# Edge-set loads issued by ScalarE instead of SyncE in a graph-transformer kernel

### What is the reference?

```python
xn = _layernorm(x, axis=-1)
# L0_gnn: the edges give the places of the weights
row, col = (edge_index[0], edge_index[1])       # src, dst
W = jnp.zeros((OUTDIM, INDIM)).at[row, col].add(nnz_weight)
gnn = xn @ W.T + bias
# L0_mix
q, k, v = split_heads(xn @ Wq), split_heads(xn @ Wk), split_heads(xn @ Wv)
q, k = jax.nn.elu(q) + 1.0, jax.nn.elu(k) + 1.0
kv = jnp.einsum('bhnd,bhne->bhde', k, v)
...
x = x + gnn + mix
x = x + _L0_ffn_ref(_layernorm(x, axis=-1)[None], L0_ffn_rhs)[0]
...
```

### What does the change do?

SyncE now issues only the loads of tokens and items, the items as soon as a slot of `raw` is free. ScalarE issues the set loads: the first two in tile 5 of the token loop, each later one ahead of its work on the tile where `SET_AT` places the set before it, after a wait for the set that held the buffer. Five VectorE operations of `place_edges` and the wait for their data move to the start of VectorE's program, ahead of the layer norm.

```diff
@@ sync
                     load_item(2)
                     load_x(8)
                     load_x(9)
-                    load_item(3)
-                    sp.wait_ge(keys_out, 16)
-                    for n in range(2):
-                        ed.load_set(sp, n)
-                    load_item(4)
-                    load_item(5)
-                    for i in range(4):
-                        for tile in range(0 if i else TT, 2 * TT):
-                            if tile % TT in (1, 4):
-                                n = 2 * (2 * i + tile // TT) + 4 + (tile % TT > 1)
-                                if n < 18:
-                                    load_item(n)
-                            if (i, tile) in SET_AT:
-                                n = SET_AT.index((i, tile))
-                                if 1 <= n and n + 1 < SETS:
-                                    sp.wait_ge(set_done, n)
-                                    ed.load_set(sp, n + 1)
+                    for n in range(3, 18):
+                        load_item(n)
@@ scalar
                         if j == 4:
                             take_root(2)
+                        if j == 5:
+                            act.wait_ge(keys_out, 16)
+                            for n in range(2):
+                                ed.load_set(act, n)
                         if j >= 2:
                             k_feature(0, j - 2)
...
+                    def next_set(i, tile):
+
+                        if (i, tile) in SET_AT:
+                            n = SET_AT.index((i, tile))
+                            if 1 <= n and n + 1 < SETS:
+                                act.wait_ge(set_done, n)
+                                ed.load_set(act, n + 1)
...
                             if i:
+                                next_set(i, j)
                                 cast_item(2 * i, j)
                                 k_feature(i, j)
                         for j in range(TT):
+                            next_set(i, TT + j)
                             cast_item(2 * i + 1, j)
@@ vector
                                              ALU.mult, ALU.add).then_inc(keyed, 1)
+                    dve.wait_ge(edges_in, 48)
+                    dve.tensor_copy(srcf, src_i)
+                    dve.tensor_copy(dstf, dst_i)
+                    link(dve.tensor_scalar(high_i, src_i, 5, None, ALU.logical_shift_right))
+                    link(dve.tensor_copy(highf, high_i))
+                    link(dve.scalar_tensor_tensor(lowf, highf, -32.0, srcf, ALU.mult, ALU.add))
...
                     def place_edges():
-                        dve.wait_ge(edges_in, 48)
-                        dve.tensor_copy(srcf, src_i)
-                        dve.tensor_copy(dstf, dst_i)
-                        link(dve.tensor_scalar(high_i, src_i, 5, None, ALU.logical_shift_right))
-                        link(dve.tensor_copy(highf, high_i))
-                        link(dve.scalar_tensor_tensor(lowf, highf, -32.0, srcf, ALU.mult, ALU.add))
```

### Where does the old version spend its time?

How to read it: one execution, slowest core, us unless ns; L and a number is a source line. 1 busy time by engine, 2 the same in 40 slices (tenths; PEclk the granted TensorE clock), 3 DMA queues, 4 the chain that set the end, 5 groups by cost and what they waited for, 6 DMA issues and landing times. The chain is left out here.

```text
span 2660.5 us, 32172 instructions
## 1 busy us (share of the span) xinstructions
PE 2195.7 (83%) x12453; PEld 1941.0 (73%) x12453; DVE 1084.3 (41%) x1466; ACT 544.2 (20%) x878; POOL 1272.0 (48%) x724
## 2 busy tenths in 40 slices
PE   4989879687765364799999999997698984799997
PEld 4989868577765254799976666663698984789897
DVE  7676757621316783411135555554503104111111
ACT  4212223310101011100033434333101012122221
POOL 2177878432544156566468888887223100111121
PEclk9999989789887586799999999997799975899999
DMA  6654566597451011332157777776612149487963
GB/s 226 247 109 106 104 168 142 89 107 156 82 108 17 9 40 40 121 80 60 34 166 232 229 233 235 229 236 206 249 42 91 60 135 376 131 282 254 316 210 55
DMA packets 251220, 399.92 MB, mean 150 GB/s; under 512 B 145607, under 2 KB 169950, under 8 KB 244706
## 3 DMA queue, kind: packets, MB, share of 16 engines
q1 hardware_dynamic: 78252, 271.62, 28.9%
q0 software_dynamic: 148512, 58.56, 15.0%
q10 hardware_dynamic: 24342, 68.19, 8.5%
HBM read 248.06 MB, written 149.54 MB: 149 GB/s over the span
## 5 line engine op out<-in xcount | busy, mean ns | idle before, releaser
L76 PE MATMUL ps<-rh,wh 128*128 128x418 f32 x1344 | 502.2, 374 | 113.0 <-DVE rl L1341 57.3
L77 PE MATMUL ps<-rl,wh 128*128 128x418 f32 x1344 | 480.6, 358 | 0.0
L78 PE MATMUL ps<-rh,wl 128*128 128x418 f32 x1344 | 479.6, 357 | 0.0
L218 POOL DMA_INDIRECT cnt_flat<-edge_counts x160 | 325.0, 2031 | 227.2 <-DMA cnt_flat<-edge_counts 190.3
L210 POOL DMA_INDIRECT w_flat<-edge_weights x160 | 335.6, 2097 | 198.4 <-DMA w_flat<-edge_weights 106.4
L76 PE MATMUL ps<-wh,rh 128*128 128x256 f32 x1280 | 369.5, 289 | 47.5 <-DVE xres L813 21.7
L76 PEld LDWEIGHTS ps<-rh,wh 128*128 128x128 f32 x1344 | 258.2, 192 | 168.8 <-issue 106.9
L77 PE MATMUL ps<-wl,rh 128*128 128x256 f32 x1280 | 366.9, 287 | 0.0
L78 PE MATMUL ps<-wh,rl 128*128 128x256 f32 x1280 | 366.5, 286 | 0.0
L76 PEld LDWEIGHTS ps<-wh,rh 128*128 128x128 f32 x1280 | 248.2, 194 | 50.7 <-DVE xres L813 23.4
L77 PEld LDWEIGHTS ps<-rl,wh 128*128 128x128 f32 x1344 | 259.6, 193 | 7.0 <-issue 3.4
(11 more groups left out here) (328 smaller groups left out, 3476.1 us busy)
## 6 DMA issues: line engine op xcount, KB each, us to landing
raw<-moe SPq DMA_DIRECT2D x64, 512.0 KB, 5.2
moe_hi<-wh SPq DMA_DIRECT2D x64, 512.0 KB, 2.6
moe_lo<-wl SPq DMA_DIRECT2D x64, 512.0 KB, 4.1
expert_high<-moe_hi SPq DMA_DIRECT2D x16, 1376.0 KB, 14.4
expert_low<-moe_lo SPq DMA_DIRECT2D x16, 1376.0 KB, 19.3
w_flat<-small_rows POOLq DMA_DIRECT2D x4, 4096.0 KB, 26.2
raw<-w_flat POOLq DMA_DIRECT2D x24, 512.0 KB, 5.5
expert_high<-moe_hi SPq DMA_DIRECT2D x8, 1536.0 KB, 25.0
```

The source lines that it names most:

```text
L76: pe.matmul(out, lh, rh, start=first, stop=False)
L77: pe.matmul(out, lh, rl, start=False, stop=False)
L78: return pe.matmul(out, ll, rh, start=False, stop=last)
L218: pool.indirect_dma_start(out=cnt_flat[:, :], out_offset=bass.IndirectOffsetOnAxis(ap=self.c_index[:, t:t + 1], axis=0), in_=self.count[:, ...
```

### What were the times without the change?

| | |
|---|---|
| median of 3 runs | 2667.63 us (2662.69 to 2673.87) |
| profiled execution, time | 2662.69 us |
| profiled execution, span | 2660.5 us |
| TensorE matmuls busy | 2195.7 us (83% of the span) |
| VectorE busy | 1084.3 us (41%) |
| ScalarE busy | 544.2 us (20%) |
| GpSimd busy | 1272.0 us (48%) |
| mean granted clock of TensorE | 0.895 |

### Did it help?

The edit cost 0.52% of the run time.

| | before | after |
|---|---|---|
| median | 2667.63 us (2657.33 to 2673.87, 7 runs) | 2679.99 us (2678.04 to 2682.33, 7 runs) |
| profiled execution, span | 2660.5 us | 2687.7 us |
| TensorE matmuls busy | 2195.7 us | 2187.9 us |
| mean granted clock | 0.895 | 0.894 |

The ratio after to before is 1.0052, with a 95% interval of 1.0038 to 1.0067: 12 us slower by the medians, 14 us (0.0052 x 2668) by the ratio. The profiled execution before, at 2662.69 us, lies low in its runs and that after, at 2689.53 us, lies above its seven timed ones, so their spans differ by 27 us; a difference of two spans is not the measured cost.

The account below looks back on a forecast made before the run. The prediction took GpSimd's chain of 84 scatter-adds, from the first ready edge group, to bound the first phase. Its terms, 6 + 2 - 1 = 7 us saved, gave 2660 us, with a range of 2648 to 2672.

Parts of the forecast that it names:

- about 1 us for the five edge operations: Start of VectorE's program, first phase: the five edge operations now ahead of the layer norm cost about 1 us.
- GpSimd's adds are the last to end in the first phase: First phase: it ends by when the first edge group is ready plus 84 scatter-adds of 2.63 us each, not by the tiles.
- shorter waits of TensorE there buy nothing: First phase: TensorE's 21.7 us of waits for key rows lie off the path, so losing most of them saves nothing.
- the last set of the first group asked for 3 us earlier and joined 6 us earlier: First edge group, on the path: its last set, asked for some 3 us earlier, is joined about 6 us earlier.
- The wait of GpSimd of about 2 us: GpSimd's adds in the first phase: one wait of about 2 us may go too.
- the waits: First phase, off the path: most of VectorE's 67.6 us idle for set loads and TensorE's 21.7 us for key rows should go.

### Why was the prediction wrong?

I forecast 2660 us, 7 us faster, and the kernel took 2679.99 us, 12 us slower. The main cause is the part that I had priced at 1 us: the wait for the edge data and the five operations, put ahead of the layer norm. Added alone to the kernel before, they cost a ratio of 1.0047 (12.6 us, interval 1.0025 to 1.0069); the change without them ran at 1.0001.

1. **The step that failed: "about 1 us for the five edge operations".** That is a sum of durations, and the wait for their data has no term in the forecast. The three loads (78 to 82 KB each) were issued by 2.5 us but landed at 16.4 us in the changed kernel: VectorE idled 10.93 us for them, with eight token and item loads of 512 KB each (4 MB) under way on the other queue. With those held back until the three had landed, they were there by 6.4 us. By the Trainium skill, "DMA: Bandwidth & Descriptors", section "Queues, rings and completion order", each DMA engine takes turns, a packet at a time, between the queue rows it has work for. The late landing of a small transfer beside a large one agrees with that, but no row here shows the turns. The trace before had a warning: a store of 78.1 KB to `key_s`, issued at 6.09 us, took 11.9 us to land; it stood in SyncE's own queue behind the large loads, so it shows only how long these took.

2. **The operations were also slower than 1 us.** In the changed kernel they took 4.1 us, against 1.2 us with the edge data sent first, where they run at 6.41 us. One cast takes 2.26 us at 17.92, beside GpSimd's subtraction at 17.71 for 2.37 us, and 0.24 us when GpSimd is idle. By "SBUF — State Buffer" of the Trainium skill, section "Who interferes with whom", a cast of VectorE in a mode that uses both ports contends with GpSimd for the port pair that they share, and the one that issues second is blocked until the other ends; the ends at 20.18 and 20.08 us agree.

3. **The delay went through to the end of the phase.** TensorE starts once VectorE has taken the means and roots and normalised the first token tiles: at 33.1 us instead of 22.13. TensorE then transposes the tiles, which frees room for the last token loads; the fourth item is loaded behind these, GpSimd splits it and only then zeroes the matrices (62.47 us instead of 49.97). The first of the 84 adds starts 10.2 us later and the next phase 10.9 us later. With the wait and the five operations alone the start moved by 11.2 us and the next phase by 11.4 us. For smaller shifts single traces do not settle it: with the wait alone the start moved by 7.45 us and the next phase by 4.2 us, with the set loads alone the start did not move (21.7 us) and the next phase still came 4.0 us later; these two traces are from another chip than that of the kernel before.

4. **Right: GpSimd's adds are the last to end in the first phase**, and shorter waits of TensorE there buy nothing. The phase restarts about 6 us after the start of the 84th add, before and after. This rests on reading the traces; no run took adds out. And the lead was small: in the kernel before, VectorE's last operation of the phase ends at 342.04 us and the 84th add at 344.11. A chain of adds shortened by 7 us would have saved some 2 us (an estimate from these two rows) unless VectorE became faster too.

5. **Wrong: the last set of the first group asked for 3 us earlier and joined 6 us earlier.** I blamed the item loads ahead of the set loads in SyncE's queue. They did hold them up, but by half as much: the last set of that group (set 3) was issued at 95.91 us, 1.56 us after VectorE had freed its buffer at 94.35, behind an item load at 95.52. With ScalarE issuing, and the five operations back in their place, it went out 0.03 us after its buffer was free, yet at 95.87 us, for VectorE freed the buffer only at 95.84. VectorE had come to its first set at 86.43 us instead of 84.95. In the trace ScalarE issues the first four set loads from 56.48 to 63.88 us, its next token cast comes at 64.79 instead of 59.35, and VectorE waits for it; that this is the whole of the 1.5 us was not tested. Set 3 was then joined from 118.07 us instead of 116.78, with the zeroing of the matrices under way in both kernels (its fourth part was issued at 98.50 us instead of 90.92), and the first add came at 124.73 instead of 123.44. The wait of GpSimd of about 2 us that I took off did not go either: beyond the first add it waited 2.5 us for a group before, 8.3 us with ScalarE's set loads and 7.5 us in the whole change. In the whole change an earlier first group would not have helped at all, since the first add waited for the zeroing until 133.6 us.

6. **Half right: the waits.** VectorE's idle time for set loads fell from 67.6 to 38.9 us and TensorE's for key rows from 21.7 us to none, but as ScalarE now stands before the value copies until a buffer is free, TensorE waited 30.3 us for those, of which 14.5 us at once. These are the figures with the set loads alone moved to ScalarE; the time shows neither gain nor loss beyond 5 us (ratio 1.0001, interval 0.9983 to 1.0018). Moving an issue from an idle engine to one on the tiles' path only moved the wait.

Beyond the first phase the two profiled executions drift 16 us further apart, all of it before GpSimd first reads the finished matrices back (646.05 us before, 673.80 after). Over the whole span GpSimd's adds wait 120.7 us for each other against 106.4 us. The medians differ by only 12 us, about what the first phase shows (10.9 us); whether the drift belongs to the change or to these two executions was not tested.

### What carries over to other kernels?

Before work is moved to the front of an engine's program, price the wait for its data and not only its operations: look in the trace for when a transfer of that size lands while the big first loads are under way. In an in-order engine, a wait for something that nothing needs yet delays all that stands behind it. And before a load is moved to another queue to be sooner, see how long after its buffer came free it was issued (here 1.56 us): another queue can give no more than that, and an issue costs the new engine time of its own.

### What was not expected of the hardware?

Three loads of about 80 KB each, issued on a queue of their own at 1.2 to 2.5 us, were complete only at 16.4 us (16.9 and 17.1 us in two other kernels) while another queue moved 4 MB, yet by 6.4 us with that queue held back. And the cast of 125 x 160 int32 to float32 took 0.24 us with GpSimd idle and 2.26 us beside its subtraction of 2.37 us. Last, an issue is not always short: the fourth set load on ScalarE's queue held it for 4.31 us at 59.57, where later ones took 0.26 to 0.71 us.
